# A graph-attention and quantised feed-forward kernel: row-tiled gate, up and down products, and a reordered tail

## What was changed

It does six things. The small Newton step of the inverse standard deviation has one operation less, with ScalarE's root fed by the variance itself (scale and bias in the activation). ScalarE normalises all three row tiles of the second layer norm. The last low part of `WO` is made on GpSimd. Rounding, gate and up products go by row tiles (gate by pieces of one row tile, up by the first two row tiles and then the third), and hidden values are rounded by row tiles. Both spreads of the down scales are made ahead of the maximum. In the tail VectorE makes all six scalings first, GpSimd adds the first three blocks of 512 and VectorE the last three; ScalarE issues the last store.

```diff
-        GATE_UP_BANKS = ((0, 1, 2), (3, 4, 5))
-        TURN_ORDER = (0, 1, 3, 4, 2, 5)
-        ACT_PIECES = (0, 2, 3, 5)
+        GATE_UP_BANKS = ((0, 3, 1), (2, 4, 5))
+        TURN_ORDER = (0, 3, 1, 4, 2, 5)
+        ACT_PIECES = (0, 1, 2, 5)
+
+        ROW_GROUPS = (slice(0, 2 * P), slice(2 * P, 3 * P))
...
+            for b in range(NT):
+                sp.wait_ge(out_first, b + 1)
+                store(b // 2, b % 2 * HALF, (b % 2 + 1) * HALF)
+            for b in (NT, NT + 1):
+                sp.wait_ge(out_second, b - NT + 1)
+                store(b // 2, b % 2 * HALF, (b % 2 + 1) * HALF)
+            sp.wait_ge(out_second, NT)
+            store(NT - 1, HALF, HALF + HALF // 2)
             sp.wait_ge(stored, 16 * (2 * NT + 1))
...
 
-            for m in range(NT):
-                pool.wait_ge(ffn_out_ready, m + 1)
-                pool.tensor_tensor(rows[:, m, 0:HALF], rows[:, m, 0:HALF], ffn_out[:, m, 0:HALF], ALU.add) \
+            pool.wait_ge(lo_split, unit(WO, KT - 1))
+            low_part(unit(WO, KT - 1))
+
+            for b in range(NT):
+                s = slice(b % 2 * HALF, (b % 2 + 1) * HALF)
+                pool.wait_ge(ffn_out_ready, b + 1)
+                pool.tensor_tensor(rows[:, b // 2, s], rows[:, b // 2, s], ffn_out[:, b // 2, s], ALU.add) \
                     .then_inc(out_first, 1)
 
...
                 if n == 2:
                     pe.wait_ge(diagonals_ready, KT)
                     spread_scales(0)
-                    keep_warm(5, TOP_ROW_BANKS[0])
+                    pe.wait_ge(var_ready, 2 * NT)
+                    spread_scales(1)
+                    keep_warm(3, TOP_ROW_BANKS[0])
                     top_as_row(0)
                     spread_top(0)
-                if m < NT - 1:
-                    pe.wait_ge(norm2_ready, m + 1)
-                else:
-                    pe.wait_ge(norm2_last_ready, 1)
+                pe.wait_ge(norm2_ready, m + 1)
                 if n == TOP_BANKS[0]:
                     pe.wait_ge(quant_ready, 1)
                 for j in range(4):
                     k = 4 * c + j
                     mm = pe.transpose(bank[n][:, j * P:(j + 1) * P], normed2[:, m, k * P:(k + 1) * P], ident[:])
                 mm.then_inc(norm2_turned, 1)
-            spread_scales(1)
-
-            def gate_up(g, t, blocks):
+
+            def gate_up(g, t, blocks, columns):
                 for k in blocks:
-                    mm = pe.matmul(bank[GATE_UP_BANKS[g][t]][:, 0:N], gate_upT[:, k, g, t * P:(t + 1) * P],
-                                   xqT[:, k, :], start=(k == 0), stop=(k == KT - 1))
-                if k == KT - 1:
-                    mm.then_inc(gate_up_done, 1)
-
-            pe.wait_ge(xq_ready, NT)
+                    mm = pe.matmul(bank[GATE_UP_BANKS[g][t]][:, columns], gate_upT[:, k, g, t * P:(t + 1) * P],
+                                   xqT[:, k, columns], start=(k == 0), stop=(k == KT - 1))
+                return mm
+
+            for q, n in enumerate(TURN_ORDER):
+                c, m = n // NT, n % NT
+                pe.wait_ge(xq_ready, q + 1)
+                for t in range(IT):
+                    if q == 0:
+                        pe.wait_ge(x_rounded, ACT_PIECES.index(1) + 1 if t == IT - 1 else 1)
+                    if q == 0 and t == 1:
+                        pe.wait_ge(third_rounded, 1)
+                    if n == 2:
+                        pe.wait_ge(gates_used, t + 1)
+                    mm = gate_up(0, t, range(4 * c, 4 * c + 4), slice(m * P, (m + 1) * P))
+                    if n in (4, 5):
+                        mm.then_inc(gates_done, 1)
+                if n == 4:
+                    for t in range(IT):
+                        if t != 1:
+                            pe.wait_ge(x_rounded, len(ACT_PIECES) - (t == 0))
+                        gate_up(1, t, range(KT), ROW_GROUPS[0]).then_inc(ups_done, 1)
             for t in range(IT):
-                gate_up(0, t, range(KT // 2))
-            pe.wait_ge(xq_ready, 2 * NT)
-            for t in range(IT):
-                gate_up(0, t, range(KT // 2, KT))
-            for t in range(IT):
-                gate_up(1, t, range(KT))
+                pe.wait_ge(ups_used, t + 1)
+                gate_up(1, t, range(KT), ROW_GROUPS[1]).then_inc(ups_done, 1)
...
-                        if m == 0 and h == 0:
-                            pe.wait_ge(hq_ready, t + 1)
+                        if h == 0 and t == 0:
+                            pe.wait_ge(hq_ready, m + 1)
...
-                act.activation(newton[:, 1, m:m + 1], newton[:, 2, m:m + 1], ACT.Sqrt).then_inc(root_ready, 1)
+                act.activation(newton[:, 1, m:m + 1], mean_var[:, m, 1:2], ACT.Sqrt, bias=root_bias[:], scale=ROOT_BY) \
+                    .then_inc(root_ready, 1)
...
+                if m == NT - 1:
+                    act.activation(clip[:, 1, :], clip[:, 0, :], ACT.Sigmoid).then_inc(softplus_exp, 1)
+                act.wait_ge(std_ready, NT + m)
+                act.activation(normed2[:, m, :], rows[:, m, :], ACT.Identity, bias=newton[:, 5, m:m + 1],
+                               scale=newton[:, 0, m:m + 1]).then_inc(norm2_ready, 1)
...
+            def sigmoids(g):
+                for t in range(IT):
+                    act.wait_ge(gates_done, IT * g + t + 1)
+                    act.activation(gate_s[:, t, ROW_GROUPS[g]], bank[GATE_UP_BANKS[0][t]][:, ROW_GROUPS[g]], ACT.Sigmoid,
+                                   scale=act_scale[:, 0, t:t + 1]).then_inc(gate_sigmoid, 1)
+
+            sigmoids(0)
             for b in range(2):
                 act.wait_ge(spread_done, b + 1)
                 act.activation(spread[:, b * HALF:(b + 1) * HALF], bank[SPREAD_BANKS[b]], ACT.Copy).then_inc(spread_ready, 1)
+            sigmoids(1)
 
             act.wait_ge(quant_ready, 2)
-            act.activation(hidden_i[:, 1, :], hidden[:, 1, :], ACT.Identity, scale=top[:, 7:8]).then_inc(hidden_rounded, 1)
+            act.activation(hidden_i[:, :, P:2 * P], hidden[:, :, P:2 * P], ACT.Identity, scale=top[:, 7:8]) \
+                .then_inc(hidden_rounded, 1)
+
+            act.wait_ge(out_second, NT + 1)
+            act.dma_start(out.rearrange("(m p) f -> p m f", p=P)[:, NT - 1, HALF + HALF // 2:F],
+                          rows[:, NT - 1, HALF + HALF // 2:F]).then_inc(stored, 16)
...
-                step(dve.bn_aggr(mean_var[:, m, :], stats[:, m, 0:4 if n and m == NT - 1 else 2, :]))
-                dve.tensor_scalar(newton[:, 2, m:m + 1], mean_var[:, m, 1:2], EPS, None, ALU.add).then_inc(var_ready, 1)
+                dve.bn_aggr(mean_var[:, m, :], stats[:, m, 0:4 if n and m == NT - 1 else 2, :]).then_inc(var_ready, 1)
+                dve.wait_ge(var_ready, NT * n + m + 1)
+                dve.tensor_scalar(newton[:, 2, m:m + 1], mean_var[:, m, 1:2], -1.0, -EPS, ALU.mult, ALU.add) \
+                    .then_inc(dve_step, 1)
+                steps[0] += 1
 
             def inverse_std(n, m):
 
-                y, root, v, t, u = (newton[:, i, m:m + 1] for i in range(5))
+                y, root, negative, h, u = (newton[:, i, m:m + 1] for i in range(5))
                 dve.wait_ge(root_ready, NT * n + m + 1)
-                step(dve.reciprocal(y, root))
-                step(dve.scalar_tensor_tensor(out=t, in0=y, scalar=-0.5, in1=y, op0=ALU.mult, op1=ALU.mult))
-                step(dve.tensor_tensor(u, t, v, ALU.mult))
-                step(dve.scalar_tensor_tensor(out=y, in0=u, scalar=1.5, in1=y, op0=ALU.add, op1=ALU.mult))
+                step(dve.reciprocal(h, root))
+                step(dve.scalar_tensor_tensor(out=u, in0=h, scalar=h, in1=negative, op0=ALU.mult, op1=ALU.mult))
+                step(dve.scalar_tensor_tensor(out=y, in0=u, scalar=1.5 * ROOT_BY ** 0.5, in1=h, op0=ALU.add, op1=ALU.mult))
...
-            for i in range(RING, KT):
+            for i in range(RING, KT - 1):
                 low_part(unit(WO, i))
...
+                shift(m)
                 ends_of_rows(m)
-                normalise(m)
...
+                if n in ACT_PIECES:
+                    dve.wait_ge(x_rounded, ACT_PIECES.index(n) + 1)
                 clip_rounded(xqT[piece(n)], turned[piece(n)]).then_inc(xq_ready, 1)
 
             def round_piece(n):
                 dve.wait_ge(norm2_turned, TURN_ORDER.index(n) + 1)
-                step(dve.tensor_scalar(turned[piece(n)], bank[n].rearrange("p (k n) -> p k n", k=4), top[:, 6:7], None,
-                                       ALU.mult))
-                clip_rounded(xqT[piece(n)], turned[piece(n)]).then_inc(xq_ready, 1)
+                return dve.tensor_scalar(turned[piece(n)], bank[n].rearrange("p (k n) -> p k n", k=4), top[:, 6:7], None,
+                                         ALU.mult)
 
             top_of_row(0)
             scale_from_top(0)
-            round_piece(1)
+            round_piece(3).then_inc(third_rounded, 1)
             clip_piece(0)
+            dve.wait_ge(third_rounded, 1)
```

(120 more changed lines are left out.)

## What the kernel has to compute

```python
x = x + gnn(layernorm(x), ...)                      # three pairs of 1024x1024 projections, attention, output weights wo
def act_fake_quant(x, clip_factor):
    scale = sigmoid(clip_factor) * max(abs(x)) / 127
    return clip(round(x / scale), -128, 127) * scale
xq = act_fake_quant(layernorm(x), clip_x)           # 384 x 1024
gate = xq @ wq(w_gate).T ; up = xq @ wq(w_up).T     # 384 x 352, weights rounded row by row in the same way
h = act_fake_quant(silu(gate) * up, clip_down)
x = x + h @ wq(w_down).T                            # 384 x 1024
```

## Where the time went without the edit

| what | value |
|---|---|
| median of 3 runs | 351.52 us (351.32 to 352.11) |
| profiled execution: its own time, its span | 351.5 us, 349.8 us |
| PE busy | 325.4 us, 93% |
| DVE, ACT, POOL busy | 262.5, 175.6, 178.8 us |
| mean granted TensorE clock | 0.993 |
| low parts on VectorE (L998) | 38, mean 1336 ns |
| low parts on GpSimd (L381) | 18, mean 2580 ns |
| GpSimd's last additions (L472) | 3, mean 1264 ns |
| weight loads of the gate and up products (L758) | 48, median 98 ns |

### Profiler output for the unedited kernel

The page is one execution under the profiler, slowest core; times in us unless marked ns, Lnnn a source line. Parts: engine busy times, 40 slices in busy tenths (PEclk is TensorE's granted clock), DMA queues, the critical chain, the costliest instruction groups (busy, mean ns, idle before and its releaser), DMA issues.

```text
span 349.8 us, 5234 instructions
## 1 busy us (share of the span) xinstructions
PE 325.4 (93%) x1886; PEld 298.0 (85%) x1887; DVE 262.5 (75%) x481; ACT 175.6 (50%) x288; POOL 178.8 (51%) x177
## 2 busy tenths in 40 slices
PE   0699999999999999999999999999999999998980
PEld 0698998888999999999999989999998888887640
DVE  4999899775477676958998477687768853698785
ACT  2932653343334355554334488777989833304500
POOL 6499794767777677300286446446476640000012
PEclk9999999999999999999999999999999999999997
DMA  7776736373635464853334540433053300000004
GB/s 303 251 239 242 262 109 209 121 243 120 197 105 182 142 195 130 298 219 116 125 123 148 154 131 0 107 105 88 25 162 106 120 2 0 1 2 0 2 13 167
DMA packets 18648, 46.01 MB, mean 132 GB/s; under 512 B 4048, under 2 KB 9024, under 8 KB 18624
## 3 DMA queue, kind: packets, MB, share of 16 engines
q1 hardware_dynamic: 14464, 38.69, 33.8%
q10 hardware_dynamic: 1952, 4.59, 4.0%
q0 software_dynamic: 2208, 2.42, 2.4%
HBM read 38.58 MB, written 3.96 MB: 122 GB/s over the span
## 4 chain that ended last, share of the span: by engine, by line
PE 79%; DVE 11%; POOL 4%; ACT 3%; issue 1%; DMA 1%; DVEq 0%; ACTq 0%; POOLq 0%
PE psum L479 22%; PE psum L481 21%; PE psum L480 21%; PE psum L618 5%; PE psum L583 2%; POOL w_lo L381 2%; PE psum L584 2%; PE psum L758 2%; DVE ffn_out L1371 1%; DVE pT_lo L1223 1%; DVE rows L1258 1%; DVE extremes L1269 1%; DMA rows<-x_rows 1%; DVE rows L1380 1%; DVE stats L1261 1%
## 5 line engine op out<-in xcount | busy, mean ns | idle before, releaser
L425 POOL DMA_INDIRECT layer<-staged x48 | 55.8, 1163 | 22.0 <-issue 10.7
L795 ACT ACTIVATE w_hi<-raw 128x1024 fp32r<-128x1024 f32 x56 | 58.6, 1054 | 16.6 <-PE psum L481 15.7
L479 PE MATMUL psum<-xT_hi,w_hi 128*128 128x384 f32 x192 | 65.0, 339 | 2.0 <-DVE xT_lo L1041 1.2
L480 PE MATMUL psum<-xT_lo,w_hi 128*128 128x384 f32 x192 | 64.7, 337 | 0.0
L481 PE MATMUL psum<-xT_hi,w_lo 128*128 128x384 f32 x192 | 64.7, 337 | 0.0
L998 DVE TENSOR_TENSOR w_lo<-raw,w_hi 128x1024 fp32r<-128x1024 f32 x38 | 50.5, 1336 | 11.0 <-ACT w_hi L795 10.7
L381 POOL TENSOR_TENSOR w_lo<-raw,w_hi 128x1024 fp32r<-128x1024 f32 x18 | 46.3, 2580 | 9.2 <-ACT w_hi L795 6.1
L451 POOL TENSOR_SCALAR probs<-probs,row_inv 128x384 f32<-128x384 f32 x48 | 27.3, 588 | 38.8 <-DVE row_inv L1092 38.8
L843 ACT ACTIVATE yT_hi<-psum,bias 128x384 fp32r<-128x384 f32 x24 | 14.0, 583 | 59.6 <-PE psum L481 59.6
L479 PE MATMUL psum<-yT_hi,w_hi 128*128 128x384 f32 x128 | 43.3, 338 | 0.0
L480 PE MATMUL psum<-yT_lo,w_hi 128*128 128x384 f32 x128 | 43.1, 337 | 0.0
(11 more groups left out here) (176 smaller groups left out, 711.2 us busy)
## 6 DMA issues: line engine op xcount, KB each, us to landing
raw<-weights SPq DMA_DIRECT2D x56, 512.0 KB, 3.6
ffn_raw<-w_gate_up ACTq DMA_DIRECT2D x6, 512.0 KB, 4.5
layer<-picked SPq DMA_DIRECT2D x3, 576.0 KB, 7.2
rows<-x_rows SPq DMA_DIRECT2D x3, 512.0 KB, 4.2
k_hi<-k_hi SPq DMA_DIRECT2D x16, 96.0 KB, 3.1
k_lo<-k_lo SPq DMA_DIRECT2D x16, 96.0 KB, 3.2
ffn_raw<-w_down ACTq DMA_DIRECT2D x4, 352.0 KB, 5.3
out_rows<-rows SPq DMA_DIRECT2D x5, 256.0 KB, 2.1
```

The source lines that it names most:

```text
L425: pool.indirect_dma_start(layers[g], bass.IndirectOffsetOnAxis(ap=staged[b][:, 0, g:g + 1], axis=0), staged[b][:, 1, g:g + 1], None).then_ ...
L479: pe.matmul(out_ap, a_hi, b_hi, start=first, stop=False)
L480: pe.matmul(out_ap, a_hi, b_lo, start=False, stop=False)
L795: act.activation(w_hi[:, r, :], raw[r][:], ACT.Copy).then_inc(hi_split, 1)
```

## Timing with the edit

Faster: a run takes 1.6% less time than it did.

The kernel after takes 346.58 us (median of 4 runs, 346.13 to 347.02); the kernel before, run beside it, 351.81 us (351.32 to 353.31). The ratio is 0.9837, with a 95% interval of 0.9816 to 0.9859: faster, by 5.2 us between the medians and 5.7 by the ratio, and 0.4 us outside the forecast range of 347.0 to 350.3. The profiled execution of after took 347.02 us, its span is 345.0 us (before 349.8), so the two traces differ by 4.8 us.

The account below looks back on a forecast made before the run. The change acts in the last 50 us, one chain through several engines, where most freed VectorE time is worth little; the terms sum to about 3.2 us faster, giving 348.3 us, 347.0 to 350.3 in 8 of 10 cases.

Parts of the forecast that it names:

- the term for the row tiles: Gate, up and down products: earlier first product, finer products, reduction (0.6 us saved) and earlier down product (0.8 us saved).
- scalings first and additions behind them: Tail: six scalings first, then 1.8 us of additions by VectorE, ends about 1.3 us sooner.
- stores that pile up: End of the tail: piled-up stores give 0.4 us of the gain back.
- the first norm: First layer norm: loses a Newton operation and a wait, 0.3 us gained.
- an earlier first product: First gate product: waits for one rounded piece, not three; starts about 0.9 us after the scale is known instead of 1.7.
- the finer products: Gate and up products: cut into 128 columns, 96 small ones; the block goes from 7.97 to about 8.3 us.
- a shorter reduction: Behind the gate and up products: reduction of only the last 128 columns saves 0.6 us.
- an earlier down product: Down product: quantising by row tiles starts it after one pair of operations instead of three, 0.8 us saved.
- the feared way to a slower kernel: 128-column products paced by weight load, 98 ns not 57: 96 add 3.9 us, kernel 352.3 us; slower 0.05.
- VectorE's earlier finish: Before the transposes: VectorE finishes earlier, but TensorE still ends the last output quarter near 317.0; freed time worth little.
- the row of maxima: After the 16 transposes: turned near 321.3 instead of 321.52, about 0.3 us gained, despite both spreads and three warming products.

## Looking back

### Why the prediction was wrong

The direction was right; the forecast of 348.3 us was 1.7 us too slow because two gains had no term in its sum, and the term for the row tiles was some three times too large. These errors partly cancel, and that the time fell only 0.4 us outside the range owes something to this. (The terms of the sum make 3.3 to 3.4 us, where it says 3.2.)

**The main cause.** Some 2.9 us come from the new order of the tail (VectorE makes all scalings first, GpSimd adds the first three blocks and VectorE the last three), for which the forecast had 0.9: with that part alone undone the kernel took 349.68 us, 0.9919 of the kernel before, and not 346.58 us, 0.9837. The forecast had 1.3 for scalings first and additions behind them, and that held: VectorE's last addition came 1.44 sooner relative to the first scaling. It then took 0.4 off for stores that pile up. That was the step that failed: in its place stands a gain of 1.3, since the program ended 4.24 us behind VectorE's last addition before and 2.95 after. Before, what it waited for last was not the stores but GpSimd, whose queue is released some 4.6 us after the end of its last operation, in all eight traces (4.55 and 4.61 in those of before and after). GpSimd added the left half of the last row tile until 344.95 and held the program until 349.5, though the stores had landed at 348.1; after, its last addition is done at 340.22. Taking just this one addition from GpSimd in the old kernel made it 0.46% faster (0.9954, 0.9927 to 0.9981), and giving GpSimd one idle operation of 0.19 us behind everything in the new one kept the program open 2.4 us past its stores, where it had been 0.3. The page before had the sign of it: 4.24 us between VectorE's last addition (345.56) and the end of the span, of which a store's median of 2.1 to landing explains only half. The chain of waits did not show it, since it ends with the last work and not with the queues. The additions themselves were a little dearer than forecast, 2.30 us and not 1.8: the first of 512 columns took 1.03 while GpSimd added until 340.22, the second 0.6.

**The stages that the change does not touch.** The forecast gave them nothing but 0.3 for the first norm. The norm gave nothing that shows: with the old norm the kernel took 346.45 us, and its first product started at 16.20, with the new one at 16.25. But the stretch from the first product to the end of the output product became 1.09 us shorter, 299.70 instead of 300.79. The change declares a tile of 4 bytes in the midst of the others; in the built program everything behind it moves by 32 bytes, and TensorE's products of 384 columns then follow each other every 0.1733 us where they had taken 0.1767 (from 90 to 125) or 0.1758 (from 200 to 262). Products of 256 columns in the output product gain too (0.113 instead of 0.118), while those of 384 columns from 125 to 200 stay at 0.1734. The kernel before with just such an unused tile has the new spacing and is 0.36% faster (0.9964, 0.9941 to 0.9987), 1.3 us. Which tile it is, and why these 32 bytes matter, was not tried; the parts of the activations that are multiplied go from 32 bytes behind a multiple of 64 (`xT_hi` at byte 103840 of a partition) to a multiple of 64 (103872).

**The row tiles.** The forecast had an earlier first product (0.8), the finer products at a cost of about 0.35, a shorter reduction (0.6) and an earlier down product (0.8): some 1.9 together. Undone alone they were worth 0.6 us in time, which is within the noise, and 0.5 in the trace. The first product did come 0.59 nearer to the maxima, and the 120 finer products (96 of 128 columns, 24 of 256) took 8.15 us where 8.3 was forecast. Their weight loads, still 98 ns each in the median, did not set the pace, which was the feared way to a slower kernel: at 98 ns, 120 of them one behind the other would make 11.8 us. The reduction was the term that failed: behind the last product the last step of the maximum began 1.52 us later (330.70 to 332.22), before 1.34. The forecast counted the last 128 columns alone, but VectorE still had most of the last row tile in its queue, as the timeline of after shows:

```profile
328.65 0.95 DVE L1392 TENSOR_REDUCE top<-hidden 128x3 f32<-128x768 f32 x1
...
329.52 0.86 DVE L1380 SCALAR_TENSOR_TENSOR gate_s<-psum,act_scale,gate_s 128x128 f32<-128x128 f32 x3
330.41 0.74 DVE L1386 SCALAR_TENSOR_TENSOR hidden<-psum,act_scale,gate_s 128x128 f32<-128x128 f32 x2
...
331.18 0.42 DVE L1392 TENSOR_REDUCE top<-hidden 128x2 f32<-128x256 f32 x1
331.52 0.34 DVE L1386 SCALAR_TENSOR_TENSOR hidden<-psum,act_scale,gate_s 128x128 f32<-128x128 f32 x1
331.89 0.29 DVE L1392 TENSOR_REDUCE top<-hidden 128x1 f32<-128x128 f32 x1
```

The earlier down product gave 0.29 and not 0.8: the old kernel had already started it while the later two of its three roundings were made, so that behind the last one (337.25) only the last of the first three products stood ahead of the first scaling, 0.49 us later; the new one starts all three behind its first rounding, and from the first of them (335.04) to the first scaling it takes 0.63.

**What held.** TensorE set the end of the output product in both kernels, and VectorE's earlier finish was worth little: its maxima were ready 2.95 us behind that end (318.90) instead of 4.50 (321.47), but where TensorE had waited for them before, it now had both spreads and its warming products ahead of them and turned them only at 319.97. So of 1.55 us the row of maxima gained 0.53, where 0.3 was forecast (the moved low part, the moved normalisations and the spread were not undone alone); the 16 small products of the two spreads overlap (1.95 us, not twice 1.06). The Trainium skill, in "SBUF — State Buffer", section "Who interferes with whom", says that a VectorE instruction with two SBUF inputs contends with a GpSimd instruction that reads SBUF. The trace agrees: before, the first quarter added by VectorE from 344.30 ended at 345.23, 0.93 us while GpSimd added until 344.95, and the second took 0.41.

### What to carry to other kernels

Look at the very end of the program apart from the chain of work: which engine's queue is released last, and how long after its last operation. An engine with a long release, here GpSimd, should get its last work early, even if another engine must do a little more. And where a change adds or removes a tile, compare the rate of untouched stages too: a shift of addresses alone moved this kernel by 0.36%.

### What the runs showed of the hardware

GpSimd's queue was released 4.6 us behind its last operation in all eight traces, whether that was an addition of 512 columns (340.22 to 344.83) or of one (341.52 to 346.1).

TensorE's rate in products of 384 columns depended, in some stages, on where the tiles lie: from 90 to 125, 0.1767 or 0.1733 us for each with the same instructions.

In the trace of the kernel before with one addition moved, the granted clock fell to its lower level (1.2 GHz) right behind the chain of maxima. The rows give the stretch, its length, the busy time and count of PE, PEld, DVE, ACT and POOL, the granted clock, DMA share and GB/s:

```profile
322.20:323.50 1.30, 0.65 (x3) 0.37 (x3) 0.52 (x3) 1.30 (x2) 0.00 (x0) 1.00 0.00 0
323.50:327.00 3.50, 3.45 (x17) 3.43 (x18) 2.95 (x9) 2.54 (x4) 0.00 (x0) 0.51 0.00 0
```

The same stretches of the kernel before:

```profile
321.50:322.80 1.30, 0.65 (x3) 0.37 (x3) 0.53 (x3) 1.30 (x2) 0.00 (x0) 1.00 0.00 0
322.80:324.70 1.90, 1.84 (x17) 1.82 (x18) 1.78 (x6) 1.68 (x4) 0.00 (x0) 1.00 0.00 0
```

TensorE had been busy for 0.65 of 1.30 us in both, and the same 17 operations then took 3.5 us instead of 1.9: 1.6 us that one execution pays and another does not. It shows in one of the three profiled executions with a spread behind the maxima, and in none of the five with both spreads ahead of them; whether those are free of it in every run was not tried.
